# Low half of the expert weights: one scaled subtraction on VectorE in place of a ScalarE rescale and a GpSimd subtraction

## The diff under test

ScalarE's second pass, which scaled the raw chunk in place, is gone, and ScalarE signals after the high half. GpSimd's subtraction is gone. VectorE computes the low half from the raw chunk with one `scalar_tensor_tensor`, `raw * WS - high`, at three places of its step: after `maxima(b, 1)`, after `qk_low(1, b + 1)`, and at the end of the step (in the last sequence's step the second and third both stand at the end).

```diff
 def split_chunk(b, buf):                       # ScalarE
     act.wait_ge(w_in[buf], (b + 1) * 16)
     raw = region_w[:, buf * WE:(buf + 1) * WE]
-    act.activation(w_hl[HI][:, bass.ds((b * WC + buf) * WE, WE)], raw, ACT.Copy, scale=WS)
-    act.activation(raw, raw, ACT.Copy, scale=WS).then_inc(whi_done, 1)
+    act.activation(w_hl[HI][:, bass.ds((b * WC + buf) * WE, WE)], raw, ACT.Copy,
+                   scale=WS).then_inc(whi_done, 1)
...
-def w_low(b, buf):                             # GpSimd, and its four calls in GpSimd's step
-    pool.wait_ge(whi_done, b * WC + buf + 1)
-    c = (b * WC + buf) * WE
-    pool.tensor_tensor(w_hl[LO][:, bass.ds(c, WE)], region_w[:, buf * WE:(buf + 1) * WE],
-                       w_hl[HI][:, bass.ds(c, WE)], ALU.subtract).then_inc(wlo_done, 1)
...
+def w_low(b, buf):                             # VectorE
+    dve.wait_ge(whi_done, b * WC + buf + 1)
+    c = (b * WC + buf) * WE
+    dve.scalar_tensor_tensor(out=w_hl[LO][:, bass.ds(c, WE)], in0=region_w[:, buf * WE:(buf + 1) * WE],
+                             scalar=WS, in1=w_hl[HI][:, bass.ds(c, WE)], op0=ALU.mult,
+                             op1=ALU.subtract).then_inc(wlo_done, 1)
...
     if has(b):                                 # VectorE's step
         maxima(b, 1)
+        w_low(b, 0)
     if has(b - 1):
         denominators(b - 1, 1)
...
         qk_low(1, b + 1)
+    if has(b) and not final(b):
+        w_low(b, 1)
     if has(b + 2):
         row_stats(b + 2, st1, ln1_a)
...
         norm(b - 1, xn2, mv2, rs2, rstd2, xn2_done, x2h_done)
+    if final(b):
+        w_low(b, 1)
+    if has(b):
+        w_low(b, 2)
```

More of the change, by code:

```diff
@@ L624, in step @@
                     x2_low(b - 2)
-                    w_low(b - 1, 2)
                 if has(b + 1):
@@ L628, in step @@
                 if has(b):
-                    w_low(b, 0)
-                    if not final(b):
-                        w_low(b, 1)
                     add_bo(b)
@@ L636, in step @@
                     rstd(b - 1, var2, ve2, rs2, rstd2)
-                if final(b):
-                    w_low(b, 1)
                 if has(b + 2):
@@ L642, in step @@
                     x2_low(b - 1)
-                if has(b) and not final(b):
-                    w_low(b, 2)
             steps(pool, step)
```

## The computation

```python
x = x + tanh(g_xattn[0]) * attention(layernorm(x), ctx_1024, Wq, bq, Wk, bk, Wv, bv, Wo, bo)
x = x + tanh(g_ffn[0]) * moe(layernorm(x), Wg, W1, b1, W2, b2, W3, b3)
# moe: top-2 of 8 experts by xt @ Wg.T, softmax over the two, and for each chosen expert
#      (silu(xt @ W1.T + b1) * (xt @ W2.T + b2)) @ W3.T + b3
```

## Baseline

| | us |
|---|---|
| median of 3 runs | 444.05 (443.14 to 444.58) |
| span of the profiled execution | 441.7 |
| VectorE busy | 284.0 (64% of the span) |
| ScalarE busy | 205.5 (47%) |
| GpSimd busy | 235.3 (53%) |
| TensorE matmul busy | 314.4 (71%) |

### One profiled run, no edit

One profiled execution on the slowest core, in us unless ns is written; L12 is line 12 of the kernel. 1 busy time (PEld: TensorE's weight loads), 2 busy tenths in 40 slices (PEclk: granted clock), 3 DMA queues, 4 the chain that ended last, 5 costly groups with the idle time before them and its releaser, 6 DMA issues.

```text
span 441.7 us, 9252 instructions
## 1 busy us (share of the span) xinstructions
PE 314.4 (71%) x2844; PEld 216.0 (49%) x2867; DVE 284.0 (64%) x573; ACT 205.5 (47%) x334; POOL 235.3 (53%) x241
## 2 busy tenths in 40 slices
PE   0676777867777865310489888888989897979840
PEld 0464556655665643210255555555655564656530
DVE  3554989989897887589066555656565655555540
ACT  4266776876767657110234343434443434343320
POOL 6054665748566553326415655656565656555441
PEclk9869999999998999655599999999999999999995
DMA  7847365563554550185102323223332323232210
GB/s 250 239 146 167 121 174 165 189 192 119 166 162 146 136 180 25 47 321 184 44 19 37 57 37 55 41 48 46 48 48 37 60 42 48 44 60 37 41 14 0
DMA packets 28933, 44.10 MB, mean 100 GB/s; under 512 B 6544, under 2 KB 23056, under 8 KB 28784
## 3 DMA queue, kind: packets, MB, share of 16 engines
q1 hardware_dynamic: 21424, 34.36, 25.0%
q0 software_dynamic: 7488, 9.48, 13.2%
HBM read 29.04 MB, written 9.37 MB: 87 GB/s over the span
## 4 chain that ended last, share of the span: by engine, by line
DVE 23%; PE 19%; issue 18%; DMA 18%; POOL 11%; SPq 4%; ACT 3%; POOLq 1%; DVEq 1%; ACTq 0%
PE ps L720 14%; DMA region_x<-token_rows,row_in 7%; DMA region_a<-k_lo 7%; POOL out L685 6%; DVE rden L1028 6%; DVE row_max L1018 4%; SPq L314 3%; DVE row_max L1017 2%; DVE ctx_lo L1039 2%; DMA out<-y_out,row_out 2%; PE ps L770 2%; POOL region_x L673 2%; DVE region_w L1296 2%; POOL region_x L663 2%; DMA constants<-in_consts 1%
## 5 line engine op out<-in xcount | busy, mean ns | idle before, releaser
L720 PE MATMUL ps<-ffn_w_hi,region_x 128*128 x312 | 100.2, 383 | 11.1 <-issue 10.0
L685 POOL DMA_INDIRECT out<-y_out,row_out x39 | 62.5, 1603 | 62.3 <-ACT y_out L547 34.2
L1292 DVE COPY slot_gate<-region_x 128x1 f32 x39 | 6.0, 154 | 85.4 <-PE ps L720 85.4
L673 POOL DMA_INDIRECT region_x<-token_rows,row_in x39 | 41.9, 1075 | 33.3 <-POOL row_in L670 31.1
L720 PE MATMUL ps<-ffn_w_lo,region_x 128*128 x156 | 59.6, 382 | 0.0
L595 POOL TENSOR_TENSOR ffn_w_lo<-region_w,ffn_w_hi 128x1024 f16<-128x1024 f32 (+1 forms) x24 | 51.3, 2140 | 13.7 <-ACT region_w L398 13.6
L720 PE MATMUL ps<-ffn_w_hi,region_w 128*128 x312 | 57.5, 273 | 0.2 <-DVE region_w L1309 0.2
L535 ACT ACTIVATE region_w<-ps 128x512 f16<-128x512 f32 x39 | 23.3, 597 | 66.4 <-PE ps L933 66.4
L720 PEld LDWEIGHTS ps<-ffn_w_hi,region_x 128*128 128x128 f16 x312 | 30.7, 99 | 46.8 <-issue 15.2
L1296 DVE SCALAR_TENSOR_TENSOR region_w<-ps,region_a 128x512 f32<-128x512 f32 x78 | 50.2, 686 | 0.5
L720 PE MATMUL ps<-ffn_w_lo,region_w 128*128 x156 | 42.5, 273 | 0.0
(11 more groups left out here) (157 smaller groups left out, 728.9 us busy)
## 6 DMA issues: line engine op xcount, KB each, us to landing
region_w<-in_wffn SPq DMA_DIRECT2D x24, 512.0 KB, 4.2
region_a<-in_bffn SPq DMA_DIRECT2D x1, 5120.0 KB, 14.6
region_a<-in_y SPq DMA_DIRECT2D x8, 256.0 KB, 3.6
region_a<-q_hi SPq DMA_DIRECT2D x16, 128.0 KB, 3.0
region_a<-k_hi SPq DMA_DIRECT2D x16, 128.0 KB, 3.4
out<-region_x SPq DMA_DIRECT2D x8, 256.0 KB, 4.8
token_rows<-x2h SPq DMA_DIRECT2D x8, 256.0 KB, 2.3
region_x<-in_x SPq DMA_DIRECT2D x1, 1792.0 KB, 12.2
```

Source lines behind the costliest of these rows:

```text
L673: pool.indirect_dma_start(xg[q], None, rows, bass.IndirectOffsetOnAxis(ap=row_in[q][:, :], axis=0),).then_inc(xg_in[q], 16)
L685: pool.indirect_dma_start(out_flat, bass.IndirectOffsetOnAxis(ap=row_out[q][:, :], axis=0), yo[q][:, :], None, bounds_check=N - 1, oob_is_ ...
L720: mm = pe.matmul(dst, left(a, k), right(c, k), start=(n == 0), stop=(n == 3 * kts - 1))
```

## Measured

New time over old: 1.0078, so slower.

| | before | after |
|---|---|---|
| median (range), 16 runs each | 444.19 us (441.2 to 447.31) | 447.39 us (445.65 to 450.61) |
| span of the profiled execution | 441.7 us | 445.7 us |
| VectorE busy | 284.0 us | 295.8 us |
| ScalarE busy | 205.5 us | 185.0 us |
| GpSimd busy | 235.3 us | 190.9 us |

The ratio of after to before is 1.0078, with a 95% interval of 1.0055 to 1.0101: some 3 us slower. The profiled executions stand 4.0 us apart.

A forecast was written before the change was run, and what follows sets the result against it. VectorE was taken to bound the attention steps: 3.7 us added, 1.75 given back, about 1.0 hidden, so 1.0 longer a step, 7 us over seven. Put half a microsecond lower, this gave 450.5 us, range 446 to 456.

The forecast's parts named there:

- VectorE is the limit inside the attention steps: In the attention steps between 60 and 80 us, VectorE was taken as the limit, busy 18.4 of 20 us.
- About 1.25 us for each subtraction, 3.7 a step: On VectorE in each attention step, three added 128x1024 subtractions should take about 1.25 us each, 3.7 us together.
- 1.75 us a step given back, because short VectorE instructions stand still beside GpSimd's subtractions: Each attention step should get back about 1.0 us from context_low and 0.5 to 1.0 from minus_max, 1.75 in the sum.
- Other GpSimd operations may stretch the new ones: In the attention steps, GpSimd operations that stay may lengthen VectorE's new subtractions; no size was given.
- About 1.0 us hidden in idle time, so a step is 1.0 us longer, 7 us in all: VectorE's idle time in an attention step hides about 1.0 us, leaving each step 1.0 us longer, 7 us over seven.
- the give-back: Time returned to VectorE in each attention step by shorter context_low and minus_max, put at 1.75 us.
- the strongest way to the other side: In the attention steps, 2.2 us given back and 1.6 us idle absorb the 3.7; time stays 444; chance of same 0.11.
- The stretch after 200 us is untouched: Behind the attention, the part of the kernel after 200 us was claimed not to change.

## Afterwards

### Why the prediction was right in its direction and wrong in two of its steps

The main cause of the measured 3.2 us is not on VectorE, where the work went: it is a stall of GpSimd in a stage that was not edited. With 30 idle memsets put into GpSimd's program behind the attention, and nothing else altered, the changed kernel took 443.57 us, 0.9989 of before (0.996 to 1.0017), where without them it takes 447.39, 1.0078. Taking the subtractions out of GpSimd's program moved the code behind them to another place. Between the first index copy and the first gather of the expert blocks the gap went from 0.98 to 2.53 us, and the copy stood 0.37 us longer: 1.9 us at a place where everything waits for the first gather. With 15 memsets (444.91 us, 1.0022 of before), and with GpSimd subtractions of 2 columns in the old places (444.87 us, 1.0002), the stall is gone as well. That the length of GpSimd's program sets the stall is shown by these runs. That the stall is a wait for a load of instructions is inferred: a packet of an instruction queue fell into the gap in all three kernels with the long stall, and in none of the five with the short one.

The Trainium skill, "Runtime: NRT & Kernel Launch", section on instruction fetch mechanics, says that the sequencer fetches the next block of instructions by its own DMA queue while it executes the current one, and that crossing a block's end is mostly hidden. The packet in the gap fits the first; if it is GpSimd's, this crossing was not hidden, at 1.9 us.

Point by point (minus_max, 128x8, and context_low, 128x256, are two short VectorE instructions, two of each in a step):

- "VectorE is the limit inside the attention steps": right. Without the 24 subtractions the kernel took 432.08 us, the mean step fell from 19.56 to 17.90 us, and VectorE waited for the scores again, 8.8 us between 60 and 156 us. ScalarE was not in the way: with its second pass put back the time was 448.26 us, 1.0076 of before against the changed kernel's 1.0078.
- "About 1.25 us for each subtraction, 3.7 a step": right, 1.22 and 3.66.
- "1.75 us a step given back, because short VectorE instructions stand still beside GpSimd's subtractions": the mechanism was right in the main, the size too low. minus_max went from 0.73 to 0.26 us in the mean and context_low from 1.02 to 0.43: 2.1 us. By VectorE's busy time in the three undisturbed steps, 52.5 us before and 56.4 after, 2.35 of the 3.66 us came back in each. Not all of it is the subtractions': in four of the five steps the first minus_max stood beside another GpSimd instruction, which stays, and the 0.3 to 0.5 us that it gave back there came from starting nearer to that one's end. With full GpSimd subtractions added to the changed kernel for nothing, the second minus_max of a step went back from 0.17 to 0.72 us and more, while the first stayed at 0.39 and context_low did not return to its old length.
- "Other GpSimd operations may stretch the new ones": they did not; every one took 1.215 to 1.227 us. It went the other way: the GpSimd subtraction that runs beside the new one at the end of a step (x_low, 128x512, the low half for the first layer norm) went from 1.16 to 2.21 us in the median, on an engine with room to spare.
- "About 1.0 us hidden in idle time, so a step is 1.0 us longer, 7 us in all": this sum is the first step that failed. In three undisturbed steps, 57.20 us before, the changed kernel takes 59.37 us and the variants with 15 memsets, with 30, with the subtractions of 2 columns and with ScalarE's second pass take 58.76 to 58.81. So a step is 0.5 to 0.7 us longer and not 1.0. The term that was mis-sized is the give-back, 2.35 us in place of 1.75; the idle time took 0.6 to 0.8 us, less than the 1.0. Nor does the excess add up over seven steps: one step of before took 20.50 us in its profile, 0.9 more than after the change, and the routing's matmul starts between 209.24 and 211.54 us in the five, 0.8 us on average behind the 209.54 of before. With 30 and with 15 memsets the times are not told from before by their intervals. So over the whole attention the exchange costs about a microsecond, where 7 were forecast. The course that the prediction named as the strongest way to the other side, a step as long as it was, is nearer in the time but does not hold for the undisturbed step. Whether a long step like that of 20.50 us stands in every execution of the kernel before, one profile cannot tell.
- "The stretch after 200 us is untouched": the second step that failed. Its work is, but the code's place is not, and the 1.9 us ahead of the first gather are the largest part of the 4.0 us between the profiles.

The forecast of 6.5 us over 444 was twice the 3.2 that came. That the range of 446 to 456 held 447.39 is luck: the two misses went opposite ways, 5 to 6 us too much in the attention, 1.9 too little behind it. The remainder between the two profiles, 4.0 less 1.3 and 1.9 us, is well within what single runs of one program differ by (441.2 to 447.31 us before the change).

The Trainium skill, "SBUF — State Buffer", section "SBUF: two separate sides", says that VectorE and GpSimd share one pair of ports; a VectorE instruction in a two-port mode, or with two inputs in SBUF while GpSimd reads SBUF, and a GpSimd instruction exclude each other there: the first to start holds the pair for its whole instruction, and the other stands still. The traces agree in both directions: 0.17 us of minus_max became 0.75 and ended with the old GpSimd subtraction beside it, and 1.16 us of x_low became 2.21 beside the new VectorE one, which has two inputs in SBUF.

### What to carry to other kernels

Moving work from a neighbour onto the engine that limits a stage can cost much less than the work's own time, if that neighbour's instructions held the limiting engine up. Count both: the mean duration of the short instructions beside it against their shortest (0.73 against 0.17 us here), and the limiting engine's idle time, as long as none of it is needed by the chain. Compare steps one by one before trusting their mean: one step of 20.50 us hid here that the others had become 0.5 us longer. When a difference of a microsecond or two appears in a stage that was not edited, look at an engine's issue time there, and pad that engine's program with a few idle instructions before the edit is blamed.

### What the runs showed of the hardware

An engine's program can cost time by where its instructions lie. The stall ahead of GpSimd's first gather had two values over eight profiles, 1.03 to 1.04 us and 2.50 to 2.58 us, and 15 memsets that take 0.55 us of idle time moved it from the one to the other. In all three kernels with the long stall a packet of the q14 instruction queue fell into the gap; in the other five none fell between 195 and 226 us. Which lengths of program bring the load there stays open.

A minus_max that starts while a GpSimd instruction of 1.16 to 2.14 us runs beside it ended within 0.03 us of that instruction's end (86.80 and 86.77 us, 81.48 and 81.46), and took 0.70 to 0.75 us in place of 0.17.

ScalarE and VectorE, unlike GpSimd and VectorE, did not hold each other up here: 24 more passes of 1.04 us over 128x1024 fp32 on ScalarE left VectorE's context_low at 0.43 us and its subtractions at 1.22 us.
